# A two-expert residual MLP on 8 cores: a longer warm-up of TensorE, another queue for half of x, and a re-dealt end of the program

## The diff under test

Three things. A third warm-up product of 256 columns is added to the two of 512. The second chunk of x is asked for by ScalarE's queue, behind `meta`, and no longer by SyncE's between the first and second chunks of `swi`. At the end, the projections of the second half of B are dealt out otherwise between the hidden pieces, the logits come ahead of `hidden_B(FC + 3)`, VectorE takes `low_B(FC + 3)` after the gate instead of before it and puts its terms one place earlier between the pieces, and ScalarE weighs 2, 2, 2, 2 batches instead of 3, 3, 2.

```diff
+WARM_LAST = 256
@@ SyncE
-            for c in range(DC):
-                sp.dma_start(x_raw[:, c, :], x_in[c]).then_inc(x_loaded[c], 16)
-                load_wiA(c)
-            load_wiA(2)
-            load_wiA(3)
+            sp.dma_start(x_raw[:, 0, :], x_in[0]).then_inc(x_loaded[0], 16)
+            for i in range(4):
+                load_wiA(i)
@@ TensorE
             for _ in range(WARMUP):
                 pe.matmul(hid[HIDS - 1][:, :], ones[:, :], ones[:, 0:1].to_broadcast([P, 512]), start=True, stop=True)
+            pe.matmul(hid[HIDS - 1][:, 0:WARM_LAST], ones[:, :], ones[:, 0:1].to_broadcast([P, WARM_LAST]), start=True, stop=True)
...
             gate_fold()
+            project_B(FC)
+            gate_logits()
             hidden_B(FC + 3)
-            gate_logits()
-            for s in range(FC + LAG, 2 * FC):
-                hidden_B(s)
-                project_B(s - LAG)
+            project_B(FC + 1)
+            hidden_B(FC + 4)
+            hidden_B(FC + 5)
+            project_B(FC + 2)
+            hidden_B(FC + 6)
+            project_B(FC + 3)
+            hidden_B(FC + 7)
@@ ScalarE
             act.dma_start(meta[:, :], meta_in).then_inc(meta_loaded, 16)
+            act.dma_start(x_raw[:, 1, :], x_in[1]).then_inc(x_loaded[1], 16)
...
-            for s in range(4, FC + 4):
+            for s in range(4, FC + 3):
                 relu_B(s)
...
+            relu_B(FC + 3)
+            weigh_A(0, 2)
             relu_B(FC + 4)
-            weigh_A(0, 3)
+            weigh_A(2, 4)
             relu_B(FC + 5)
-            weigh_A(3, 6)
+            weigh_A(4, 6)
             relu_B(FC + 6)
             weigh_A(6, 8)
             relu_B(FC + 7)
@@ VectorE
             i.then_inc(gate_step, 1)
-            low_B(FC + 3)
             dve.wait_ge(gate_pe, 3)
...
             dve.wait_ge(e_done, B)
+            low_B(FC + 3)
+            ordered(dve.tensor_tensor(share, by_token(e_out, 0), gate_of(0), ALU.mult))
             low_B(FC + 4)
-            ordered(dve.tensor_tensor(share, by_token(e_out, 0), gate_of(0), ALU.mult))
             ordered(dve.tensor_tensor(share, share, by_token(x_raw, 0), ALU.add))
```

## The computation

```python
def _dense(x, wi_, wo_):
    return relu(x @ wi_) @ wo_
# x: (64, 64, 256) f32; type_label: (64,) in 0..2; F = 1024
s0 = _dense(x, swi[0], swo[0])                  # shared expert A
s1 = _dense(x, swi[1], swo[1])                  # shared expert B
h  = relu(einsum('bsd,bdf->bsf', x, wi[type_label]))
eo = einsum('bsf,bfd->bsd', h, wo[type_label])  # chosen expert
gate_in = concatenate([eo[:, 0], s0[:, 0], s1[:, 0]], axis=-1)
w = softmax(relu(gate_in @ g1) @ g2, axis=-1)[:, :, None, None]
return x + eo * w[:, 0] + s0 * w[:, 1] + s1 * w[:, 2]
```

## Where the time went without the edit

| | before |
|---|---|
| time, median of 3 | 104.45 us |
| the profiled execution's own time | 104.46 us |
| span of its slowest core (core 0) | 102.3 us |
| spans of the eight cores | 102.3, 102.1, 101.5, 101.3, 101.0, 93.4, 101.4, 101.4 us |
| mean granted TensorE clock of those cores | 0.833, 0.833, 0.826, 0.830, 0.949, 0.994, 0.831, 0.827 |
| busy on core 0 | TensorE 97.2, VectorE 42.6, ScalarE 40.1, GpSimd 19.9 us |
| chain that ended last, by engine | TensorE 87%, VectorE 8% |

### One profiled run, no edit

One profiled execution on the slowest core, in us unless ns is written; L12 is line 12 of the kernel. 1 busy time (PEld: TensorE's weight loads), 2 busy tenths in 40 slices (PEclk: granted clock), 3 DMA queues, 4 the chain that ended last, 5 costly groups with the idle time before them and its releaser, 6 DMA issues.

```text
span 102.3 us, 1444 instructions; the slowest of 8 cores (93.4 to 102.3 us)
## 1 busy us (share of the span) xinstructions
PE 97.2 (95%) x536; PEld 72.9 (71%) x536; DVE 42.6 (42%) x86; ACT 40.1 (39%) x77; POOL 19.9 (19%) x26
## 2 busy tenths in 40 slices
PE   6999999999999999999999999999999999999770
PEld 3244478873558897669996584966997997999660
DVE  0284969951000018512747000172321302599961
ACT  5313787061122237614836212871611202289000
POOL 1008775087330000034000000000000000074400
PEclk9999888888888888888888888888888888888888
DMA  1999999999999999878995883000000000000041
GB/s 50 264 237 268 330 338 331 340 346 327 333 352 311 365 304 365 298 205 282 388 308 125 282 273 122 0 6 0 0 0 0 0 0 6 0 0 0 0 151 55
DMA packets 4454, 18.83 MB, mean 184 GB/s; under 512 B 864, under 2 KB 1504, under 8 KB 2656
## 3 DMA queue, kind: packets, MB, share of 16 engines
q0 software_dynamic: 1728, 12.58, 36.3%
q1 hardware_dynamic: 2304, 5.84, 19.8%
q10 hardware_dynamic: 416, 0.32, 1.0%
HBM read 18.22 MB, written 0.52 MB: 183 GB/s over the span
## 4 chain that ended last, share of the span: by engine, by line
PE 87%; DVE 8%; issue 1%; ACT 1%; POOL 0%; ACTq 0%; POOLq 0%
PE hid L309 16%; PE out_bank L330 13%; PE hid L397 9%; PE hid L362 9%; PE job_bank L422 9%; PE hid L443 8%; PE out_bank L346 7%; PE job_bank L377 6%; PE hid L436 4%; PE hid L409 2%; DVE twin_h L871 2%; DVE twin_h L866 2%; PE job_bank L346 2%; DVE twin_h L870 1%; DVE h_lo L690 1%
## 5 line engine op out<-in xcount | busy, mean ns | idle before, releaser
L690 DVE SCALAR_TENSOR_TENSOR h_lo<-hid,h_hi 128x256 fp32r<-128x256 f32 (+1 forms) x26 | 13.5, 525 | 22.7 <-ACT h_hi L542 22.5
L542 ACT ACTIVATE h_hi<-hid 128x256 fp32r<-128x256 f32 (+1 forms) x26 | 11.9, 465 | 15.3 <-PE hid L309 12.9
L708 DVE TENSOR_TENSOR home_lo<-raw,home_hi 128x1024 fp32r<-128x1024 f32 (+1 forms) x12 | 13.5, 1135 | 7.2 <-ACT home_hi L574 7.2
L309 PE MATMUL hid<-x_hi,home_hi 128*128 128x256 f32 (+1 forms) x40 | 14.5, 363 | 0.0
L309 PE MATMUL hid<-x_hi,home_lo 128*128 128x256 f32 (+1 forms) x40 | 13.2, 330 | 0.0
L309 PE MATMUL hid<-x_lo,home_hi 128*128 128x256 f32 (+1 forms) x40 | 13.2, 330 | 0.0
L574 ACT ACTIVATE home_hi<-raw 128x1024 fp32r<-128x1024 f32 (+1 forms) x12 | 11.7, 984 | 1.9 <-DMA raw<-swi_in 1.8
L309 PEld LDWEIGHTS hid<-x_hi,home_hi 128*128 128x128 f32 x40 | 8.8, 219 | 2.1 <-issue 1.3
L288 POOL TENSOR_TENSOR twin_h<-e_out,gate 128x512 f32<-128x512 f32 x1 | 1.3, 1288 | 42.7 <-DVE gate L852 42.7
L362 PEld LDWEIGHTS hid<-xs_raw,raw 128*128 128x128 f32 x64 | 9.0, 223 | 0.6 <-issue 0.5
L362 PE MATMUL hid<-xs_raw,raw 128*128 128x128 f32 x64 | 9.3, 309 | 0.0
(11 more groups left out here) (106 smaller groups left out, 158.9 us busy)
## 6 DMA issues: line engine op xcount, KB each, us to landing
raw<-swi_in SPq DMA_DIRECT2D x4, 256.0 KB, 6.5
raw<-swo_in SPq DMA_DIRECT2D x2, 512.0 KB, 8.3
raw<-swi_in SPq DMA_DIRECT2D x1, 1024.0 KB, 6.9
raw<-swo_in SPq DMA_DIRECT2D x1, 1024.0 KB, 7.9
g_sb<-g_in SPq DMA_DIRECT2D x1, 768.0 KB
x_raw<-x_in SPq DMA_DIRECT2D x2, 256.0 KB, 4.4
out<-twin_h ACTq DMA_DIRECT2D x1, 256.0 KB, 3.0
out<-twin_h SPq DMA_DIRECT2D x2, 128.0 KB, 2.1
```

What stands on the lines that cost most here:

```text
L309: mm = pe.matmul(hid[q % HIDS][:, 0:n], w[:, o:o + P], x[:, c, x0:x0 + n], start=(c == 0 and i == 0), stop=(c == DC - 1 and i == 2))
L542: act.activation(to, frm, ACT.Relu).then_inc(hid_taken, 1)
L690: dve.scalar_tensor_tensor(out=to, in0=frm, scalar=0.0, in1=upper_part.bitcast(F32), op0=ALU.max, op1=ALU.subtract).then_inc(h_lo_done, 1)
L708: dve.tensor_tensor(lo[:, a:b], src[:, a:b], hi[:, a:b].bitcast(F32), ALU.subtract).then_inc(w_lo_done, 1)
```

## A guess before measuring

TensorE was taken to bound the kernel to about 88 us, then VectorE to its last piece at 96.8 us. Terms: +0.4 - 0.2 - 0.5 = -0.3 us, so 104.15 us, range 103.1 to 105.2 us.

## Measured

Run time went up by 2.0%.

With the change the kernel took 106.85 us (median of 4 runs, 106.74 to 107.28), against 104.35 us before (104.23 to 105.32) on the same chip: the ratio is 1.0196, with a 95% interval of 1.0114 to 1.0278. It is slower by about 2%, and lies outside the range that was forecast. The comparisons leave out executions in which cores of one die run at a lower granted clock than the rest, and the ratios are those of the others; medians are over all executions.

The account below looks back on a forecast made before the run.

Parts of the forecast that it names:

- may land a few tenths later, mostly behind the warm-up: Start: first weights, sharing transfers with x's second chunk on its own queue, land a few tenths later, mostly hidden; no term.
- way to the other side: Start: weights land past the longer warm-up, 1.2 us lost, end gives nothing: 105.6 us; slower by over 1% 0.15.
- the end's gain of 0.7 us: End: 0.2 us from an earlier maximum of the logits, 0.5 us from VectorE's second sum overlapping less with GpSimd's.
- The term for the third warm-up product: Start, core 0: real work begins 0.82 us later behind the longer warm-up, of which 0.4 us is lost.
- half of a delay as lost: Start, core 0: if the half rate ends when it did, only half of the 0.82 us delay is lost, 0.4 us.
- TensorE is the bound to 88 us: From its first product to about 88 us TensorE bounds the kernel, so what delays the first products counts.

## Afterwards

### Why the prediction was wrong

It forecast 104.15 us, a change of -0.3 us, within 103.1 to 105.2; measured were 106.85 us, 2.5 us over the kernel before (ratio 1.0196, interval 1.0114 to 1.0278). On core 0, the slowest, the start lost 2.2 us where 0.4 was forecast, and the end lost 0.3 us where a gain of 0.7 was.

**Main cause.** The second chunk of x, moved from behind the first weights in SyncE's queue to a queue of its own, shares the transfers with the first weights, and those land 1.9 us later on core 0: TensorE's first real product starts at 6.56 to 6.97 us on the eight cores instead of 4.57 to 5.39. With the loads put back and the rest of the change kept, the kernel took 104.52 us beside 104.80 us for the kernel before. With the move alone it took 105.71 us. The whole change, measured again beside the kernel before, took 105.83 us against 104.24. With the second chunk asked for only after the first had landed, the first real product started at 5.3 to 5.4 us again.

**The step that failed: "may land a few tenths later, mostly behind the warm-up".** That was said of the first weights once the second chunk of x had a queue of its own. The mechanism was named, its size was not worked out, and the sum had no term for it. Both pieces have 256 KB and were asked for within 0.02 us of each other (1.18 and 1.20 us), and on core 0 both were there only at 6.8 to 6.9 us, which is close to where the second one landed before (it was taken at 7.23 us). That row was at hand; taking it as the moment at which both are there would have given some 2 us. It is no law: on the other cores the chunk came up to 0.8 us behind the weights, and on one core of a second profile of the changed kernel the weights were there by 5.5 us and the chunk at 6.5. The prediction's way to the other side (weights that land past the longer warm-up, 1.2 us lost at the start, 105.6 us) had the right mechanism, too small.

The Trainium skill, in "DMA: Bandwidth & Descriptors", section "Queues, rings and completion order", states that each DMA engine takes turns between the queues that it has work for. Where both pieces were asked for together, core 0's trace agrees: they landed within 0.2 us of each other. Where the chunk was asked for at 4.02 us, the trace doesn't: it took 10.9 us, while 256 KB at a third of the 323 GB/s moved from 9 to 15 us would be 2.4 us (an estimate), and between the request and 9.5 us only SyncE's queue moved packets. There the measurement decides.

**The second step that failed: the end's gain of 0.7 us** (0.2 us from an earlier maximum of the logits, 0.5 us from two sums of VectorE that overlap less with GpSimd's). The maximum did come 0.26 us earlier and the two sums did take 0.46 us less, as forecast. But what VectorE does next ran into GpSimd's third sum: the sum of the last term went from 1.20 to 1.78 us on core 0, and VectorE's last piece ended 0.3 us later. The collision was moved, not removed. With nothing changed but the end, the kernel took 104.42 us beside 104.80, and cores at full clock needed 14.65 to 14.67 us from the first gate product to VectorE's last instruction, before 14.61 and 14.62.

**The term for the third warm-up product** (0.4 us lost on core 0) was not on the path: it was hidden by the late weights, and with the loads as before it moved the first split product by 0.15 us on average, less than the cores of one run differ.

**The clock.** The sum took half of a delay as lost, on the condition that the rate rises when it did. It did not. Behind the idle stretch of 2.00 us core 0's granted clock fell to 0.50 from 7.3 to 10.7 us, and four to five passes of the first products took twice their time, where three did before. So all of the delay was lost there and a little more, 2.2 us up to the first split product. Core 6 lost 2.3 us: its rate rose only at 10.0 us. Five cores whose first passes ran at the full rate lost 0.7 to 1.5 us, and core 5 gained 0.6, since its rate had risen only at 10.4 us before the change.

**What the prediction rightly had:** TensorE is the bound to 88 us on the slow cores, so a later start is paid in full there. It is not so on every core. At full clock most cores of the kernel before idle for 6 to 8 us near 50 us, because a gather of 1 MB goes out ahead of B's first weights; with a wait added that holds the last two gathers behind those weights, the idle stretch was gone from all eight cores. A late start can spare a core that wait: with the move alone six cores of the profile took 92.2 to 95.6 us, and with 3.8 to 6.1 us of idle time put near 10 us (the second chunk asked for late) the whole kernel took 100.96 us, 3.9% less than before. The changed kernel is slower all the same, because the slowest core sets the time, and it is one whose clock settles at 0.81 (all eight in the profile after) or one that still has the wait.

What stays open: the split of the 2.5 us into start and end is read from the traces of the first measurement; in the runs with single parts of the change few cores were at 0.81. It is open too why most cores were at 0.81 in the first measurement (38 of the changed kernel's 48 core spans) and few in those runs, and whether the idle stretch near 10 us keeps the clock from falling to 0.81. In none of the 32 core spans of that kernel did it fall so, but neither did it in any of the 104 of the kernel before beside it, so this is not shown.

### What to carry to other kernels

A transfer that is not urgent, asked for early in another queue, is not free: it takes transfers from the urgent one, which landed 1.5 to 2.2 us later here. Order the loads of the start by need in one queue, or hold the later one back by an event, but not so long that it meets the bulk of the traffic (10.9 us for 256 KB here). Where two queues race for the transfers in mid-kernel and one of them is released by TensorE's progress, fix their order by a wait: cores of this kernel that had the wait took 100 to 103 us in one profile, and with the order fixed full-clock cores took 92.5 to 97.9 us. And read spans core by core before you explain a difference of the slowest.

### What the runs showed of the hardware

- The granted clock has three levels in these runs. One is 1.00. One is 0.50, behind idle stretches: of 2.00 us on core 0 after the change, of 3.8 to 6.1 us on all cores where the second chunk came late, and of 6 to 8 us near 50 us, where it stood for 6.8 to 10.2 us. It did not fall behind each: core 1 of the kernel with the move alone idled for 1.89 us and stayed at 1.00. The third is 0.81, which set in at 9.3 to 15.8 us on the cores that had it and lasted to the end. The Trainium skill, "TensorE: Matmul & The Clock Gate", section "Seeing it yourself", tells of a current limiter that takes a whole die to 13/16 (0.81) once three of its cores run dense products. The level agrees. The extent doesn't: in the run with the loads as before, cores 0 and 1 had a mean clock of 0.83 while cores 2 and 3 of the same die stood at 0.96, and the measurement decides.
- The views show a granted clock of 1.00 in the first microseconds although the warm-up's passes take 0.95 us each (3.78 us for four), twice what the same passes take later. The trace's first clock record comes only with the rise: at 7.1 us on core 0 before the change, at 10.0 us on core 6 after it. At the start the durations have to be read, not the clock.
- The same piece of 1 MB landed 6.6 us after it was asked for where it went out 0.14 us ahead of two gathers, and 12.7 us where it went out 0.08 us behind the second of them. On five cores it went out between the two, and there it took 11.8 to 13.5 us too.
- A piece of 256 KB asked for at 4.02 us by ScalarE's queue had its first packet at 9.5 us, while SyncE's queue, which had been asked for eight pieces by then, moved packets all the time.
